# Strassen's seven block products for half of the k pairs of a graph layer

**Profile.** One profiled execution on the slowest core, in us unless ns is written; L12 is line 12 of the kernel. 1 busy time (PEld: TensorE's weight loads), 2 busy tenths in 40 slices (PEclk: granted clock), 3 DMA queues, 4 the chain that ended last, 5 costly groups with the idle time before them and its releaser, 6 DMA issues.

```text
span 418.6 us, 4749 instructions
## 1 busy us (share of the span) xinstructions
PE 408.6 (98%) x1916; PEld 341.3 (82%) x1916; DVE 225.5 (54%) x264; ACT 152.4 (36%) x121; POOL 25.2 (6%) x110
## 2 busy tenths in 40 slices
PE   5899999999999999999999999999999999999996
PEld 5788888888888888888888888888888888888885
DVE  3898878788666633344445544433336444444422
ACT  4445253442525333333333333333333333333310
POOL 2231121211100100000000100000000000000000
PEclk9899999999999999999999999999999999999999
DMA  8989468564426975545555956555555855555002
GB/s 267 409 307 382 168 244 310 192 259 142 187 100 252 355 297 183 192 179 186 186 193 195 376 219 203 200 202 200 189 183 184 283 189 192 194 196 200 0 2 100
DMA packets 16471, 88.92 MB, mean 212 GB/s; under 512 B 1857, under 2 KB 1857, under 8 KB 6977
## 3 DMA queue, kind: packets, MB, share of 16 engines
q1 hardware_dynamic: 15120, 80.75, 53.2%
q0 software_dynamic: 1040, 7.34, 4.4%
q10 hardware_dynamic: 288, 0.52, 0.4%
HBM read 84.41 MB, written 4.19 MB: 212 GB/s over the span
## 4 chain that ended last, share of the span: by engine, by line
PE 95%; DVE 2%; DMA 2%; issue 1%; ACT 0%; ACTq 0%; DVEq 0%
PE acc L383 29%; PE acc L385 29%; PE acc L384 29%; PE acc L426 2%; PE acc L427 2%; PE acc L428 2%; DMA w3raw<-w 2%; PE acc L412 1%; DVE hL L300 0%; DVE bn L275 0%; DVE vf L312 0%; DVE res L327 0%; DVE V L337 0%; ACT V L236 0%; DVE xc L290 0%
## 5 line engine op out<-in xcount | busy, mean ns | idle before, releaser
L263 DVE TENSOR_TENSOR aL<-raw,aH 128x2048 fp32r<-128x2048 f32 x67 | 153.5, 2292 | 153.5 <-ACT aH L206 153.5
L383 PE MATMUL acc<-aH,V 128*128 128x512 f32 x544 | 214.1, 394 | 0.0
L384 PE MATMUL acc<-aH,V 128*128 128x512 f32 x544 | 212.5, 391 | 0.0
L385 PE MATMUL acc<-aL,V 128*128 128x512 f32 x544 | 212.5, 391 | 0.0
L206 ACT ACTIVATE aH<-raw 128x2048 fp32r<-128x2048 f32 x67 | 128.2, 1914 | 174.7 <-PE acc L385 174.7
L385 PEld LDWEIGHTS acc<-aL,V 128*128 128x128 f32 x544 | 102.4, 188 | 22.1
L384 PEld LDWEIGHTS acc<-aH,V 128*128 128x128 f32 x544 | 102.6, 189 | 20.4
L383 PEld LDWEIGHTS acc<-aH,V 128*128 128x128 f32 x544 | 102.6, 189 | 20.4
L220 ACT ACTIVATE hH<-acc 128x512 fp32r<-128x512 f32 x16 | 9.5, 595 | 57.9 <-PE acc L412 57.9
L426 PE MATMUL acc<-w1H,hH 128*128 128x256 f32 x64 | 18.4, 287 | 4.7 <-DVE hL L300 4.6
L300 DVE SCALAR_TENSOR_TENSOR hL<-acc,hH 128x512 fp32r<-128x512 f32 x16 | 11.0, 690 | 18.2 <-ACT hH L220 18.2
(11 more groups left out here) (31 smaller groups left out, 81.0 us busy)
## 6 DMA issues: line engine op xcount, KB each, us to landing
raw<-adj SPq DMA_DIRECT2D x64, 1024.0 KB, 4.8
X<-xn SPq DMA_DIRECT2D x16, 256.0 KB, 6.4
w2s<-w SPq DMA_DIRECT2D x16, 256.0 KB, 3.2
res<-xt POOLq DMA_DIRECT2D x4, 1024.0 KB, 6.2
raw<-xg SPq DMA_DIRECT2D x3, 1024.0 KB, 4.9
out<-res POOLq DMA_DIRECT2D x3, 1024.0 KB, 5.1
raw<-xg SPq DMA_DIRECT2D x2, 512.0 KB, 7.1
out<-res SPq DMA_DIRECT2D x4, 256.0 KB, 2.5
```

Source lines behind the costliest of these rows:

```text
L263: nc.vector.tensor_tensor(aL[:, c % HL], raw[:, c % RAW], aH[:, c % HL].bitcast(f32), ALU.subtract)\
L383: nc.tensor.matmul(acc[:, bank], V[:, kh, i, 0, n], high, start=first, stop=False)
L384: nc.tensor.matmul(acc[:, bank], V[:, kh, i, 1, n], high, start=False, stop=False)
L385: return nc.tensor.matmul(acc[:, bank], V[:, kh, i, 0, n], low, start=False, stop=last)
```

**Timings so far.**

| what | value |
|---|---|
| time, median of 3 runs (lowest to highest) | 420.31 us (418.3 to 420.31) |
| profiled execution: its time, its span | 420.35 us, 418.6 us |
| TensorE matmuls busy | 408.6 us, 98% of the span, 1,916 instructions |
| TensorE weight loads busy (beside matmuls) | 341.3 us, 82% |
| VectorE busy | 225.5 us, 54% |
| ScalarE busy | 152.4 us, 36% |
| GpSimd busy | 25.2 us, 6% |
| DMA | 88.92 MB, mean 212 GB/s |
| chain that ended last | TensorE 95%, VectorE 2%, DMA 2% |

**Reference program.**

```python
N, F = 4096, 256            # float32 throughout; adj is (4096, 4096), weight is (256 + 4096 + 256, 256)
h = maximum(layernorm(x), 0.0)
support = concatenate((adj @ h, adj, L0_gnn_x), axis=1)
return x + support @ weight + bias
```

**Change tried.** In passes 1 to 3 the odd pairs (8 of the 17 chunks of a pass) are computed by a Strassen-type scheme: seven block products of 21 matmuls. It needs four combinations of the four adj blocks (`S`, made by VectorE in three instructions, then split in high and low parts like a chunk) and four of the V blocks (`T`, made once in the first pass by GpSimd, then split). Such a chunk takes two slots, one with three of its own blocks and one with the four sums. Seven products go to seven banks, of which four (`BA`, `BE`, `BF`, `BG`) are shared terms; at the end of a pass they are added up in `E` and combined with the four result banks. All passes after the first therefore use the same four result banks. The raw ring goes from four to three, as does the ring of x and W2; `res`, `xc`, `hH`, `hL` and `vf` have one buffer in place of two. Pass 0 keeps eight products per chunk.

The diff, cut to its core:

```diff
-RAW = 4
-HL = 3
-XRING = 4
+RAW = 3
+RING = 3
+XRING = 3
 EPS = 1e-5
 WARMUP = 14
-HALF = 2
-A11, A21, A12, A22 = range(4)
+A22, A11, A12, A21 = range(4)
+G11, G21, G12, G22 = range(4)
+S1, S3, S2, S4 = range(4)
+T1, T3, T2, T4 = range(4)
+BA, BE, BF, BG, C11, C12, C21, C22 = range(8)
+FAST = tuple(range(1, PAIRS, 2))
+ORDER0 = (PAIRS, *range(PAIRS))
+ORDER = (PAIRS, *(i for j in range(0, PAIRS, 2) for i in (j + 1, j)))
+def pass_of(c):
+    return c // STEPS
+def pair_of(c):
+    return (ORDER if c >= STEPS else ORDER0)[c % STEPS]
+def fast(c):
+    return c >= STEPS and pair_of(c) in FAST
+def first_group(c):
+    return c + sum(fast(d) for d in range(c))
...
+        T = sb("T", [P, len(FAST), 2, 4, P], f32r)
         raw = sb("raw", [P, RAW, 4, G])
-        aH = sb("aH", [P, HL, 4, G], f32r)
-        aL = sb("aL", [P, HL, 4, G], f32r)
-        X = sb("X", [P, XRING, 2, F])
-        w2s = sb("w2s", [P, XRING, 2, F])
-        w1raw = sb("w1raw", [P, FH, F])
-        w3raw = sb("w3raw", [P, FH, F])
-        w1H = sb("w1H", [P, FH, F], f32r)
-        w1L = sb("w1L", [P, FH, F], f32r)
-        res = sb("res", [P, 2, 4, G])
+        aH = sb("aH", [P, RING, 4, G], f32r)
+        aL = sb("aL", [P, RING, 4, G], f32r)
+        res = sb("res", [P, 4, G])
...
+            def vb(name, shape, dt=f32):
+                return making.enter_context(nc.sbuf_tensor(name, shape, dt))
+            X = vb("X", [P, XRING, 2, F])
+            w2s = vb("w2s", [P, XRING, 2, F])
+            w1H = vb("w1H", [P, FH, F], f32r)
+            w1L = vb("w1L", [P, FH, F], f32r)
+            xc = vb("xc", [P, 2, F])
+            hH = vb("hH", [P, FH, 2 * P], f32r)
+            hL = vb("hL", [P, FH, 2 * P], f32r)
+            vf = vb("vf", [P, 2, F])
+            Tf = vb("Tf", [P, 4, P])
+        S = sb("S", [P, 4, G])
+        E = sb("E", [P, 4, G])
...
+            load_w2(2)
+            sp.wait_ge(w1L_ready, 1)
+            sp.wait_ge(w3L_ready, 1)
             load_chunk(2)
...
+                sp.wait_ge(aL_ready, 2 * (first_group(c - RAW) + 1))
                 load_chunk(c)
             for j in range(4):
-                sp.wait_ge(evacuated, (PASSES - 1) * 4 + j + 1)
-                sp.dma_start(out[PASSES - 1, :, j], res[:, (PASSES - 1) % 2, j]).then_inc(tail_stored, 16)
+                sp.wait_ge(complete, (PASSES - 1) * 4 + j + 1)
+                sp.dma_start(out[PASSES - 1, :, j], res[:, j]).then_inc(tail_stored, 16)
...
+            def combine(s):
+                n = t_before(s)
+                b11, b12, b21, b22 = vf[:, 0, 0:P], vf[:, 0, P:F], vf[:, 1, 0:P], vf[:, 1, P:F]
+                pool.wait_ge(vf_ready, s + 1)
+                if n:
+                    pool.wait_ge(tL_ready, n)
+                nc.gpsimd.tensor_tensor(Tf[:, T1], b12, b11, ALU.subtract).then_inc(tpart, 1)
+                nc.gpsimd.tensor_tensor(Tf[:, T3], b22, b12, ALU.add).then_inc(tpart, 1)
+                pool.wait_ge(tpart, 3 * n + 1)
+                nc.gpsimd.tensor_tensor(Tf[:, T2], b22, Tf[:, T1], ALU.add).then_inc(tpart, 1)
+                pool.wait_ge(tpart, 3 * n + 3)
+                nc.gpsimd.tensor_tensor(Tf[:, T4], b21, Tf[:, T2], ALU.subtract).then_inc(tf_ready, 1)
+            invert_root(0)
             for s in range(PAIRS):
-                invert_root(s)
-                if s == 4:
-                    load_res(0)
-                if s == 8:
-                    load_res(1)
+                if s + 1 < PAIRS:
+                    invert_root(s + 1)
+                if s in FAST:
+                    combine(s)
             for p in range(PASSES - 1):
-                pool.wait_ge(evacuated, 4 * (p + 1))
-                pool.dma_start(out[p], res[:, p % 2]).then_inc(out_stored[p % 2], 16)
-                if p + 2 < PASSES:
-                    pool.wait_ge(out_stored[p % 2], 16 * (p // 2 + 1))
-                    load_res(p + 2)
-            pool.wait_ge(out_stored[0], 16 * ((PASSES - 1) - (PASSES - 1) // 2))
-            pool.wait_ge(out_stored[1], 16 * ((PASSES - 1) // 2))
+                pool.wait_ge(complete, 4 * (p + 1))
+                pool.dma_start(out[p], res[:]).then_inc(out_stored, 16)
+                pool.wait_ge(out_stored, 16 * (p + 1))
+                pool.dma_start(res[:], xt[p + 1]).then_inc(res_loaded, 16)
...
+            def slot_free(g):
+                if g >= RING:
+                    act.wait_ge(summed, 4 * (g - RING + 1))
             def a_high(c):
-                act.wait_ge(raw_loaded[c % RAW], raw_count(c))
-                if c >= HL:
-                    act.wait_ge(summed, 4 * (c - HL + 1))
-                nc.scalar.activation(aH[:, c % HL], raw[:, c % RAW], ACT.Copy).then_inc(aH_ready, 2)
+                g = first_group(c)
+                blocks = 3 if fast(c) else 4
+                raw_in(act, c)
+                slot_free(g)
+                nc.scalar.activation(aH[:, slot(g), 0:blocks], raw[:, c % RAW, 0:blocks], ACT.Copy)\
+                    .then_inc(aH_ready, 2)
+                if fast(c):
+                    act.wait_ge(s_ready, sum(fast(d) for d in range(c)) + 1)
+                    slot_free(g + 1)
+                    nc.scalar.activation(aH[:, slot(g + 1)], S[:], ACT.Copy).then_inc(aH_ready, 2)
...
+                if s:
+                    act.wait_ge(vP_ready, s)
+                nc.scalar.activation(hH[:], hT[s % 2], ACT.Relu).then_inc(hH_ready, 1)
...
+            def t_high(s):
+                n = t_before(s)
+                act.wait_ge(tf_ready, n + 1)
+                nc.scalar.activation(T[:, n, 0], Tf[:], ACT.Copy).then_inc(tH_ready, 1)
...
+            def first_sum(p):
+                act.wait_ge(summed, 4 * first_group(p * STEPS + STEPS - 1))
+                if p >= 2:
+                    act.wait_ge(complete, 4 * p)
+                nc.scalar.activation(E[:, 0], acc[:, BA], ACT.Copy).then_inc(e0_ready, 1)
...
+                if c % STEPS == 0:
+                    first_sum(pass_of(c) - 1)
+            first_sum(PASSES - 1)
...
+            def sums(c):
+                n = sum(fast(d) for d in range(c))
+                r = raw[:, c % RAW]
+                raw_in(dve, c)
+                if n:
+                    before = max(d for d in range(c) if fast(d))
+                    dve.wait_ge(aL_ready, 2 * first_group(before) + 4)
+                nc.vector.tensor_tensor(S[:, S1:S3 + 1], r[:, A21:A21 + 1].to_broadcast([P, 2, G]), r[:, A22:A11 + 1],
+                                        ALU.subtract).then_inc(spart, 1)
+                dve.wait_ge(spart, 2 * n + 1)
+                nc.vector.tensor_tensor(S[:, S2], r[:, A11], S[:, S1], ALU.subtract).then_inc(spart, 1)
+                dve.wait_ge(spart, 2 * n + 2)
+                nc.vector.tensor_tensor(S[:, S4], r[:, A12], S[:, S2], ALU.subtract).then_inc(s_ready, 1)
             def a_low(c):
-                dve.wait_ge(aH_ready, 2 * c + 2)
-                nc.vector.tensor_tensor(aL[:, c % HL], raw[:, c % RAW], aH[:, c % HL].bitcast(f32), ALU.subtract)\
+                g = first_group(c)
+                blocks = 3 if fast(c) else 4
+                dve.wait_ge(aH_ready, 2 * g + 2)
+                nc.vector.tensor_tensor(aL[:, slot(g), 0:blocks], raw[:, c % RAW, 0:blocks],
+                                        aH[:, slot(g), 0:blocks].bitcast(f32), ALU.subtract).then_inc(aL_ready, 2)
+            def s_low(c):
+                g = first_group(c) + 1
+                dve.wait_ge(aH_ready, 2 * g + 2)
+                nc.vector.tensor_tensor(aL[:, slot(g)], S[:], aH[:, slot(g)].bitcast(f32), ALU.subtract)\
...
+                if s - 1 in FAST:
+                    dve.wait_ge(tf_ready, t_before(s))
...
+            def t_low(s):
+                n = t_before(s)
+                dve.wait_ge(tH_ready, n + 1)
+                nc.vector.tensor_tensor(T[:, n, 1], Tf[:], T[:, n, 0].bitcast(f32), ALU.subtract).then_inc(tL_ready, 1)
+            def bank_done(p, j):
+                dve.wait_ge(summed, 4 * first_group(p * STEPS + STEPS - 1) + j + 1)
+            def evacuate_first():
+                dve.wait_ge(res_loaded, 16)
+                dve.wait_ge(bias_loaded, 16)
                 for j in range(4):
-                    dve.wait_ge(summed, 4 * (p * STEPS + STEPS - 1) + j + 1)
-                    nc.vector.scalar_tensor_tensor(out=res[:, p % 2, j], in0=acc[:, (p % 2) * 4 + j],
-                                                   scalar=bias_s[:, j % 2:j % 2 + 1], in1=res[:, p % 2, j],
-                                                   op0=ALU.add, op1=ALU.add).then_inc(evacuated, 1)
+                    bank_done(0, j)
+                    nc.vector.scalar_tensor_tensor(out=res[:, j], in0=acc[:, j], scalar=bias_s[:, j % 2:j % 2 + 1],
+                                                   in1=res[:, j], op0=ALU.add, op1=ALU.add).then_inc(complete, 1)
+            def fast_sums(p):
+                n = 4 * (p - 1)
+                dve.wait_ge(e0_ready, p)
```

(155 more changed lines are left out.)

87 lines of the change are left out of this document (34 added, 53 removed).

**Effect.** The edit cost 1.8% of the run time.

The kernel after takes 426.81 us (426.54 to 427.52, 4 runs) against 419.43 us before (418.3 to 420.31, 4 runs): ratio 1.018, 95% interval 1.0145 to 1.0215. It is 7.4 us slower. The profiled execution took 426.54 us, its span is 424.4 us, 5.8 us more than before.

A forecast was written before the change was run, and what follows sets the result against it. TensorE was taken to bound the last three passes; -16.3 for fewer products, +2 small stalls, +12 and +2 pass-end waits, +2.7 at the end and +1 first pass gave +3.4 us, so 423.5 us, range 413 to 431.

The forecast's parts named there:

- 72 products at 0.2267 us are worth 16.3 us: Last three passes: each of 24 converted pairs needs 21 products in place of 24, all on TensorE's path, -16.3 us.
- VectorE's work for a pair: Within passes 1 to 3: a converted and a plain pair take VectorE 9.0 us of TensorE's 10.2 us, which fits.
- about 0.1 us of play at the slots: Three slots in the converted passes: only about 0.1 us between a slot's release and its refill.
- small stalls: Converted passes: tight release and refill of the three slots makes TensorE stall a little, +2 us.
- the 2.65 put down: VectorE's block sums for a converted chunk, about 2.65 us by the rate of 2.29 us for 2048 columns.
- a row of 22 us: VectorE at pass ends: low parts, PSUM sums, evacuations, block sums and residual in one row, begun about 5.8 us before.
- The residual add and four evacuations behind the last product: Very end of the kernel: they follow the last product where 0.75 us followed it before, +2.7 us.
- The first pass: First pass: single buffers, a ring of three for x and less lead cost +1 us.
- the wait behind it: End of the first pass: VectorE's row is shorter there, so TensorE waits +2 us.
- the two long waits: Pass ends with VectorE's full row: TensorE waits about 6 us, twice, +12 us.
- The other way forecast: Pass ends: VectorE's rows overlap better, costing 2 us each, with no small stalls, about 410 us; chance of faster 0.24.

**Why the prediction was right in direction and too small in size.**

The main cause of the slowdown is VectorE's unbroken row of work where one pass ends and the next begins: the shared sums, evacuations, block sums, residual and low parts keep it busy for 21 us on end before passes 2 and 3, and TensorE loses 13.9 us behind it at the beginnings of the three passes. Passes 1 to 3 lose 17.4 us in all, more than the 16.3 us that the 72 removed matmuls save. With all extra work of VectorE and ScalarE left out and the seven products kept, the passes took 87.04 us and the kernel 406.9 us. Without the shared sums and the separate residual add at the pass ends it took 421.6 us, and 411.9 us when the same instructions stood in another order, with a pass's first block sums ahead of the evacuation. With eight products and the same buffers, slots and banks as the kernel after it took 419.9 us, as before.

- *TensorE bounds the last passes, and 72 products at 0.2267 us are worth 16.3 us.* Right: with the seven products and none of the extra work on the other engines in these passes, a pass took 87.04 us in place of 92.48.
- *VectorE's work for a pair, 9.0 us, fits into TensorE's 10.2 us, with about 0.1 us of play at the slots, so 2 us of small stalls.* The fit holds: late in a pass pairs follow each other with no wait of TensorE. The stalls were low in size, 3.5 us outside the pass beginnings (17.4 - 13.9), and the reason given for them is not what the trace shows: about 2 us of them are one loss of 0.5 to 0.8 us in the middle of each pass, and it stands behind a raw block that was loaded late, for which VectorE waited 1.3 us, not behind the refill of a slot. What the other 1.5 us are stays open. The wait is gone in a kernel with four slots and four raw buffers in place of three; the two were not tried apart. By the rate of 2.29 us for 2048 columns the block sums would be 2.3 us and not the 2.65 put down; in three instructions they took 2.60.
- *At the ends of passes VectorE has a row of 22 us, and TensorE waits about 6 us, twice, and 2 us behind the first pass.* Right in mechanism and nearly in size: 21 us of row, 5.5 us twice, and 2.9 us. The loss came in two waits and not in one, 2.65 us for the low parts of the first converted chunk and 1.95 us for those of the next plain one. The instructions took what the trace before had shown of their like: 0.69 us for a sum out of PSUM, 2.6 us for the three block sums, 2.3 us for the residual. The Trainium skill, VectorE: DVE Perf Modes, in the section on the TRN2 errata, gives a two-tensor fp32 instruction as (N + 151) / 0.96 ns; for 1536 and 1024 columns an estimate by that page is 1757 and 1224 ns, and the trace has 1750 and 1225. By that rule, with which the trace agrees, cutting the sums into more instructions would only add to them.
- *The residual add and four evacuations behind the last product cost 2.7 us.* Right in size, by luck in part: 3.90 us became 6.48. All of the residual add (2.3) and the evacuations (2.7) less the 0.75 us of before would be 4.3 us. But the residual add began at 416.04 us, before the last products were through (417.92), so only 0.4 us of it came behind them; the work behind the last product grew by 2.2 us, and the stores that follow it took 0.35 us longer.
- *The first pass costs 1 us more.* Too low: pass 1 begins 2.1 us later. By the first pass of a kernel with the new buffers and no T blocks, the single buffers and shorter rings that I had in mind cost 0.8 us, and the T blocks, the sums of V blocks made in that pass and left out of my sum, 2.4 us; an earlier start gave 1.0 back.
- *Not in the sum at all: TensorE's clock.* Behind some of the stalls of 1.9 to 2.7 us TensorE worked on for about 4 us at a granted clock of 0.56 to 0.59, which cost up to 1.7 us each time. In the profiled execution of the kernel after this happened once, in the three executions of other kernels with such stalls two or three times.

The sum went to +3.4 us and the measured change is +7.4 us. Mis-sized terms are the small stalls (2 for 3.5), the first pass (1 for 2.1) and the wait behind it (2 for 2.9); with the two long waits a little high (12 for 11) they make the 5.8 us by which the spans differ. The remaining 1.6 us lie in the choice of executions: the profiled one before took 420.35 us, 0.9 above its median, the profiled one after 0.3 us less than its median, and the rest is the difference between time and span (1.75 us before, 2.14 after). The other way forecast, that VectorE's rows overlap better, cost 2 us each and leave about 410 us, did not happen; by the prediction's own terms (-16.3 + 4 + 2 + 2.7 + 1) it would have been 413.7 us. No run shows the whole change with a better order: the one that came to 411.9 us had neither the shared sums nor the separate residual add.

**What to carry to other kernels.**

A scheme that trades TensorE work for VectorE work is to be costed where the second engine is fullest, not on its mean: here VectorE's 82% of the span hid 21 us on end, and in the steady run between pass ends the trade held but for 3.5 us. Look in an in-order engine's list for work that waits behind something late though its inputs are there: without the shared sums and the residual add, the same instructions before the evacuation in place of behind it were worth 9.7 us, part of it the slow clock behind a stall that was then gone. And price a stall of the matmul engine above its length, as the clock may fall behind it.

**What the runs showed of the hardware that was not expected.**

A short stall can cost more than itself. In the kernel after, pass 3 begins with this (windows view, granted clock third from the end):

```profile
329.50:332.60 3.10, 0.46 (x3) 0.04 (x1) 3.10 (x3) 2.93 (x2) 0.54 (x1) 1.00 0.15 61
332.60:336.50 3.90, 3.90 (x10) 3.08 (x11) 3.76 (x3) 0.00 (x0) 0.48 (x1) 0.56 0.96 353
```

Behind 2.6 us of standing still the granted clock is 0.56 over the next 3.9 us, and single products start 0.43 us apart in place of 0.227: the lower of the two levels, 1.2 in place of 2.4 GHz. That the clock has these two levels and follows how busy the array was is also what the Trainium skill says, TensorE: Matmul & The Clock Gate, in the section Part 1: The HAM clock gate; the spacings of this trace agree. It is not the length of the stall alone that decides: in pass 2 of the same execution the stalls of 2.65 and 1.95 us were followed by full clock, and with the shared sums and the separate residual add left out stalls of about 2.0 us were followed by half clock in all three passes. The same kernel therefore comes out at different times: that one took 420.12 us at a mean granted clock of 0.995 and 423.3 us at 0.986. Kernels whose stalls are close to 2 us are compared better pass by pass in the trace than by one time.

A fall of the clock also hides in a later wait. In pass 3 of the kernel after it cost 1.7 us on the products, but VectorE caught up meanwhile and the second stall was 0.5 us in place of 1.95, so passes 2 and 3 both lost 5.5 us at their beginning.
